# Expert rows loaded as exchanged 32x32 squares and turned by VectorE instead of TensorE

### Which function is being tuned?

```python
xn = layernorm(x)                                   # x: (2, 2048, 128)
x = x + mamba2(xn) + moe(xn)

def mamba2(u):                                      # 2 heads of 128, state 64, conv of 4 taps
    z, xBC, dt = split(u @ in_proj_w.T)             # 256, 384, 2
    xBC = silu(causal_conv(xBC, conv_w) + conv_b)
    y = scan(state = state * exp(dt * A) + dt * x * B,  y = state . C + D * x)
    yg = y * silu(z)
    return (yg * rsqrt(mean(yg * yg) + 1e-5) * norm_w) @ out_proj_w.T

def moe(xt):                                        # 4096 tokens, 8 experts, 2 for each token
    top_vals, top_idx = top_k(xt @ gate_w.T, 2)
    w = softmax(top_vals)
    for each token and each of its two experts e:
        out += w * (silu(xt @ w1[e].T) * (xt @ w2[e].T)) @ w3[e].T     # 128 -> 341 -> 128
```

### What does the change do?

- The rows of a block are no longer transposed by TensorE into PSUM and copied out by ScalarE. SyncE loads four blocks at a time into one of four buffers, by four DMAs, one for each 32 of the 128 columns: DMA j writes partitions 32j to 32j+31, and puts the 32x32 squares of the row blocks into exchanged places, in pieces of 32 floats (128 bytes; 512 such pieces for each block, where before a block was 128 pieces of 520 bytes). VectorE then transposes a block (128x128), which turns each square in its place. Two of the four buffers lie in the decay matrices' space, free after the last quad.
- A buffer is free once its four blocks are turned, not once their puts have landed. The gate weights and token numbers are loaded apart, into `meta`: for eight blocks first, for the other 64 in one DMA after the last output rows.
- The steps on VectorE that work out which puts must wait for the one before are cut into three pieces, placed among the first blocks; the wait for them moves from the first put to the second.
- On TensorE the last quad's output projection and squares now precede block 0. In the first part the first quad's projections precede the decay sums, on TensorE and on ScalarE, and one transposition of logits comes one step earlier.

```diff
+    S32 = 32
+    SUB = P // S32
+    G4 = 4
+    GROUPS = 4
+    R16 = G4 * GROUPS
...
+        meta = sb("meta", [P, LIST, 2])
...
-        xin = [carve([ROW]) for _ in range(R8)]
+        xin = [carve([G4 * SUB, S32]) for _ in range(2)]
...
-        m_in = sems("block_in", R8)
-        m_T, m_h1, m_h2, m_o = (sem(n) for n in ("rows_transposed", "h1_ready", "h2_ready", "expert_out_ready"))
+        m_in = sems("blocks_in", GROUPS)
+        m_first, m_meta = sem("first_block_meta_in"), sem("block_meta_in")
+        m_h1, m_h2, m_o = (sem(n) for n in ("h1_ready", "h2_ready", "expert_out_ready"))
+        in_rows = xin + [decay[:, G4 * P * k:G4 * P * k + G4 * P].rearrange("p (i c) -> p i c", c=S32) for k in range(2)]
+
...
+        sorted_g = sorted_rows.rearrange("(n p) r -> n p r", p=G4 * P)
...
-            def load_block(g, w):
+            def load_meta(lo, hi, done):
+                sp.dma_start(meta[:, lo:hi, :], sorted_v[lo:hi].rearrange("n p r -> p n r")[:, :, D:ROW]).then_inc(done, 16)
+
+            def load_blocks(g, w):
+
                 if from_(g, 1):
-                    sp.wait_ge(m_out[w], 16 * (g + 1))
-                j = R8 * g + w
-                sp.dma_start(xin[w], sorted_v[j]).then_inc(m_in[w], 16)
-
-            for w in range(R8):
-                load_block(0, w)
+                    sp.wait_ge(m_xg, R16 * (g - 1) + G4 * (w + 1))
+                src = sorted_g[GROUPS * g + w]
+                for j in range(SUB):
+                    sp.dma_start(in_rows[w][S32 * j:S32 * j + S32],
+                                 src[:, S32 * j:S32 * j + S32].rearrange("(m r) c -> r m c", r=S32)).then_inc(m_in[w], 16)
+
+            load_blocks(0, 0)
+            load_meta(0, R8, m_first)
+            load_blocks(0, 1)
+            sp.wait_ge(v_mT, QUADS)
+            load_blocks(0, 2)
             write_rows(QUADS - 2)
             write_rows(QUADS - 1)
-            rolled(sp, BLOCKS, R8, 0, R8, load_block, done=R8)
+            load_meta(R8, LIST, m_meta)
+            load_blocks(0, 3)
+            rolled(sp, LIST // G4, GROUPS, 0, GROUPS, load_blocks, done=GROUPS)
             results_out(sp)
...
+            bound = gp.to_reg(N - 1)
             gp.wait_ge(b_out, 16 * BATCH * QUADS)
-            gp.wait_ge(r_put, 1)
-
-
-            bound = gp.to_reg(N - 1)
             def put(j):
                 g, w = j // R8, j % R8
+                if j == 1:
+                    gp.wait_ge(r_put, 1)
                 if j >= 1:
                     before_ = gp.value_load(put_wait[0:1, j:j + 1], min_val=16, max_val=16 * (LIST // R8 + 1))
                     gp.wait_ge(m_out[(j - 2) % R8], landed(j - 2))
                     gp.wait_ge(m_out[(j - 1) % R8], before_)
                 gp.wait_ge(m_yo, j + 1)
-                gp.wait_ge(m_in[w], 16 * (g + 1))
+                if j == 0:
+                    gp.wait_ge(m_first, 16)
+                elif j == R8:
+                    gp.wait_ge(m_meta, 16)
                 gp.indirect_dma_start(
-                    out=token_rows, out_offset=bass.IndirectOffsetOnAxis(ap=xin[w][:, D + 1:D + 2].bitcast(U32), axis=0),
+                    out=token_rows, out_offset=bass.IndirectOffsetOnAxis(ap=meta[:, j, 1:2].bitcast(U32), axis=0),
                     in_=yo[w], in_offset=None, bounds_check=bound, oob_is_err=False,
                     compute_op=ALU.add).then_inc(m_out[w], 16)
...
+            evac_pre(0, 0, (0, 1))
+            exp_decay(0)
             exp_dt(1)
-            exp_decay(0)
-            exp_decay(1)
-            evac_pre(0, 0, (0,))
-            exp_decay(2)
-            evac_pre(0, 0, (1,))
-            exp_decay(3)
-            exp_decay(4)
+            for n in (1, 2, 3):
+                exp_decay(n)
             evac_pre(0, 0, (2,))
-            exp_decay(5)
+            for n in range(4, 8):
+                exp_decay(n)
             act.wait_ge(r_cum, 1)
             act.activation(ecum.rearrange("p r h -> p (r h)"), bank[3][:, 0:C2], ACT.Exp).then_inc(r_ecum, 1)
             act.activation(w_end[:, :, :].rearrange("p r h -> p (r h)"), bank[3][:, C2:2 * C2], ACT.Exp)
...
-            for n in (6, 7, 8):
+            for n in (8, 9, 10):
                 exp_decay(n)
             act.wait_ge(r_ecT, 1)
             act.activation(ecT[0:C2, :], bank[2][0:C2, 0:P], ACT.Copy).then_inc(r_ecS, 1)
-            for n in (9, 10, 11):
-                exp_decay(n)
+            exp_decay(11)
...
-            def evac_rows(i, w):
-                v = w % 2
-                act.wait_ge(m_T, i + 1)
-                if from_(i, 2):
-                    act.wait_ge(m_h2, i - 1)
-                act.activation(xg[v], bank[2][:, 0:P], ACT.Copy).then_inc(m_xg, 1)
-
-            evac_rows(0, 0)
+            act.wait_ge(m_first, 16)
             def moe(g, w):
...
-                if before(j + 1, BLOCKS):
-                    evac_rows(j + 1, w + 1)
                 if from_(j, 1):
                     o = (w - 1) % R8
                     act.wait_ge(m_o, j)
+                    if fixed(j) and j == R8 + 1:
+                        act.wait_ge(m_meta, 16)
                     if from_(j, R8 + 1):
                         act.wait_ge(m_out[o], 16 * (g + 1 if w >= 1 else g))
-                    act.activation(yo[o], bank[3][:, 0:D], ACT.Copy, scale=xin[o][:, D:D + 1]).then_inc(m_yo, 1)
-
-            moe(0, 0)
+                    act.activation(yo[o], bank[3][:, 0:D], ACT.Copy, scale=meta[:, bass.ds(j - 1, 1), 0]).then_inc(m_yo, 1)
+
             squares(QUADS - 1)
             copy_square_rows(QUADS - 1)
+            moe(0, 0)
             moe(0, 1)
...
-            def put_waits():
+            def meeting_blocks():
...
+
+            def opening_blocks():
+
+                at = meet[0][0:1]
                 link(ve_.tensor_tensor(be[0:1, :, 1:E], block_no[:, :].unsqueeze(2).to_broadcast([1, BLOCKS, E - 1]),
                                        at[:, 1:E].unsqueeze(1).to_broadcast([1, BLOCKS, E - 1]), ALU.is_equal))
+
+            def put_waits():
+
                 link(ve_.tensor_reduce(opens_j[0:1], be[0:1, :, 1:E], AX.X, ALU.max))
                 ve_.scalar_tensor_tensor(out=put_wait[:, 1:], in0=opens_j[0:1, 1:], scalar=16.0,
                                          in1=put_base[:, 0:BLOCKS - 1], op0=ALU.mult, op1=ALU.add).then_inc(r_put, 1)
...
-                j = R8 * g + w
+                j = R16 * g + w
                 if from_(j, 2):
                     ve_.wait_ge(m_o, j - 1)
                 ve_.tensor_copy(w3c[w % 2], w_exp[:, bass.ds(offs[w % 2] + 2 * HID, HC * D)]).then_inc(m_w3, 1)
+
+            def turn_rows(g, w):
+
+                j = R16 * g + w
+                ve_.wait_ge(m_in[w // G4], 16 * SUB * (g + 1))
+                if from_(j, 2):
+                    ve_.wait_ge(m_h2, j - 1)
+                k = SUB * (w % G4)
+                ve_.transpose(xg[w % 2], in_rows[w // G4][:, k:k + SUB, :].rearrange("p i c -> p (i c)")).then_inc(m_xg, 1)
             def first_weights():
...
-                j = R8 * g + w
+                j = R16 * g + w
                 if before(j, BLOCKS):
                     fetch(g, w)
                 if from_(j, 1):
                     activate(g, w)
+                if before(j + 1, BLOCKS):
+                    turn_rows(g if w < R16 - 1 else g + 1, (w + 1) % R16)
                 if before(j, BLOCKS):
                     fetch_w3(g, w)
             gate(QUADS - 1, 1)
+            turn_rows(0, 0)
+            turn_rows(0, 1)
+            meeting_blocks()
+            mean_square(QUADS - 1, 1)
             activate(0, 1)
+            turn_rows(0, 2)
             fetch_w3(0, 1)
+            fetch(0, 2)
+            add_input(QUADS - 1, 1)
+            activate(0, 2)
+            turn_rows(0, 3)
+            fetch_w3(0, 2)
+            opening_blocks()
+            moe(0, 3)
             put_waits()
-            mean_square(QUADS - 1, 1)
-            moe(0, 2)
-            add_input(QUADS - 1, 1)
-            moe(0, 3)
-            rolled(ve_, BLOCKS + 1, 4, 1, R8, moe, done=4)
+            rolled(ve_, BLOCKS + 1, 4, 1, R16, moe, done=4)
...
-                elif i == HALF + 2:
+                elif i == HALF + 1:
...
-            decay_sums(0)
-            decay_sums(1)
             project_conv(0, 0, 0)
-            decay_sums(2)
             project_conv(0, 0, 1)
-            decay_sums(3)
-            decay_sums(4)
+            for n in range(4):
+                decay_sums(n)
             project_conv(0, 0, 2)
-            decay_sums(5)
+            for n in range(4, 8):
+                decay_sums(n)
             cumulate()
-            for n in (6, 7, 8):
+            for n in (8, 9, 10):
                 decay_sums(n)
             turn_ecum()
-            for n in (9, 10, 11):
-                decay_sums(n)
+            decay_sums(11)
             count_routes()
...
-                if fixed(r) and r == QUADS - 1:
-                    pe.wait_ge(m_xg, 2)
-                else:
```

(20 more changed lines are left out.)

### What did one profiled run look like?

The page is one execution under the profiler, slowest core; times in us unless marked ns, Lnnn a source line. Parts: engine busy times, 40 slices in busy tenths (PEclk is TensorE's granted clock), DMA queues, the critical chain, the costliest instruction groups (busy, mean ns, idle before and its releaser), DMA issues.

```text
span 338.7 us, 8118 instructions
## 1 busy us (share of the span) xinstructions
PE 302.1 (89%) x2360; PEld 252.7 (75%) x2360; DVE 261.2 (77%) x626; ACT 177.4 (52%) x436; POOL 229.2 (68%) x208
## 2 busy tenths in 40 slices
PE   0677998789989999998998999999999999999991
PEld 0433444557666776866877999999999999999990
DVE  7958998997998999999588676666666666666750
ACT  2773869375683759476123444444444444444440
POOL 7774541778785767676311778877778787777873
PEclk9997999999997999999699999999999999999997
DMA  7999312142342314143221354554443445444430
GB/s 218 261 373 411 105 38 70 45 113 62 119 104 72 96 62 132 36 135 93 62 60 33 42 64 63 74 63 59 63 62 57 62 55 63 58 63 62 56 34 2
DMA packets 44646, 31.37 MB, mean 93 GB/s; under 512 B 6629, under 2 KB 41293, under 8 KB 44621
## 3 DMA queue, kind: packets, MB, share of 16 engines
q0 software_dynamic: 13568, 13.26, 21.3%
q1 hardware_dynamic: 28877, 16.77, 19.4%
q10 hardware_dynamic: 2176, 1.05, 1.1%
HBM read 13.59 MB, written 15.84 MB: 87 GB/s over the span
## 4 chain that ended last, share of the span: by engine, by line
PE 61%; DVE 22%; issue 5%; DMA 4%; ACT 2%; POOL 2%; SPq 1%; POOLq 1%; DVEq 0%
PE bank L1388 28%; PE bank L1419 14%; DVE work L806 8%; DMA work<-work 4%; PE bank L1263 3%; PE bank L1188 3%; PE bank L1378 2%; PE bank L1332 2%; PE bank L1316 2%; PE bank L1182 2%; POOL work L458 2%; ACT work L602 1%; PE bank L1351 1%; DVE work L845 1%; PE bank L1272 1%
## 5 line engine op out<-in xcount | busy, mean ns | idle before, releaser
L528 POOL DMA_INDIRECT out<-work x71 | 116.3, 1638 | 35.9 <-issue 24.5
L1388 PE MATMUL bank<-work 128*128 128x128 f32 x852 | 115.4, 276 | 2.0 <-DVE work L1023 1.6
L1388 PEld LDWEIGHTS bank<-work 128*128 128x128 f32 x852 | 106.4, 192 | 3.5 <-issue 2.1
L497 POOL DMA_INDIRECT sorted_rows<-rows,dest x64 | 70.1, 1095 | 29.7 <-issue 18.3
L1419 PE MATMUL bank<-xnT,work 128*128 128x128 f32 x426 | 59.3, 276 | 0.5 <-ACT work L724 0.5
L724 ACT ACTIVATE work<-bank,work 128x128 f32<-128x128 f32 x71 | 26.1, 367 | 57.3 <-PE bank L1419 57.3
L1116 DVE TENSOR_TENSOR work<-bank,work 128x384 f32<-128x384 f32 x71 | 39.5, 556 | 19.4 <-PE bank L1388 18.7
L1419 PEld LDWEIGHTS bank<-xnT,work 128*128 128x128 f32 x426 | 53.3, 192 | 0.7 <-issue 0.7
L806 DVE SCALAR_TENSOR_TENSOR work<-work,w_conv 128x512 f32<-128x512 f32 x72 | 53.1, 778 | 0.7
L1023 DVE COPY work<-w_exp 128x682 f32 x71 | 38.3, 539 | 17.7 <-issue 17.3
L716 ACT ACTIVATE work<-bank 128x384 f32<-128x384 f32 x71 | 34.8, 490 | 24.8 <-PE bank L1388 24.8
(11 more groups left out here) (167 smaller groups left out, 426.7 us busy)
## 6 DMA issues: line engine op xcount, KB each, us to landing
sorted_rows<-work POOLq DMA_DIRECT2D x9, 520.0 KB, 11.4
work<-sorted_rows SPq DMA_DIRECT2D x71, 65.0 KB, 2.0
work<-ecum_rows SPq DMA_DIRECT2D x16, 128.0 KB, 3.5
work<-work SPq DMA_DIRECT2D x16, 128.0 KB, 2.4
out<-acc SPq DMA_DIRECT2D x16, 128.0 KB
w_exp<-in_w1T SPq DMA_DIRECT2D x1, 1364.0 KB
w_exp<-in_w2T SPq DMA_DIRECT2D x1, 1364.0 KB
out<-work POOLq DMA_INDIRECT x71, 3.4
```

The lines of the kernel that those rows point to most:

```text
L497: gp.indirect_dma_start(out=sorted_rows, out_offset=bass.IndirectOffsetOnAxis(ap=dest[:, s, r:r + 1], axis=0), in_=rows[:, r, :], in_offse ...
L528: gp.indirect_dma_start(out=token_rows, out_offset=bass.IndirectOffsetOnAxis(ap=xin[w][:, D + 1:D + 2].bitcast(U32), axis=0), in_=yo[w], i ...
L1388: t = pe.matmul(to[:, P * k:P * k + P], weights[:, P * k:P * k + P], x, start=True, stop=True)
```

### What were the times without the change?

| | before |
|---|---|
| time, median of 3 | 340.98 us (339.49 to 341.68) |
| profiled execution | 340.43 us, span 338.7 us |
| TensorE matmul busy | 302.1 us (89%), 2360 instructions |
| VectorE busy | 261.2 us (77%) |
| GpSimd busy | 229.2 us (68%) |
| ScalarE busy | 177.4 us (52%) |
| chain that ended last | TensorE 61%, VectorE 22%, issue 5%, DMA 4% |

### Faster or slower?

New time over old: 0.9718, so faster.

The changed kernel takes 330.71 us (median of 4, 329.88 to 331.7) beside 340.24 us for the kernel before in the same comparison: a ratio of 0.9718, 95% interval 0.9667 to 0.9768, so 8 to 11 us less. The profiled executions have spans of 338.7 us before and 328.1 us after.

What follows compares the result with a forecast made beforehand. The prediction took TensorE to bound the third part, where the change acts most. Its sum was 341 - 7.9 (blocks) - 1 (between parts) - 0.5 (first part) + 2 (puts) = about 334 us, 8 times in 10 between 327 and 344.

Steps and rivals of the forecast that it cites:

- TensorE's place: Third part, blocks: without the transposition a block takes 2.00 us in place of 2.11 us, 7.9 us less over 71 blocks.
- VectorE would have room for the transposition: Third part: VectorE, busy 1.38 us of a block, takes 0.3 us more and stays below 2.0 us.
- The puts: Third part: put cycle of 2.14 us, as long as TensorE's, beside more load pieces; keeps about 2 us of the gain.
- the price of a piece of a row load: Loads' queue: 32 ns per packet; four times as many pieces raise the loads' share from 0.13 to roughly 0.5.
- The slower outcome that was named: Blocks: small pieces lengthen landings from 3.5 to 4.1 us, put cycle 2.25 us, 349 us; slower by over 1%: 0.17.
- the puts stand close behind TensorE: Third part: a put takes 1638 ns with 0.51 us idle before it, a 2.14 us cycle, as long as TensorE's.
- The new order of the first part: First part: the reorder gives 0 to 1 us, since VectorE is full there; 0.5 us in the sum.
- Between the stages: Between the parts: cut route steps and new order may give 1 to 3 us; counted 1 us, as block 0 leaves the gate wait.

### Why was the prediction right, and which terms were off?

Forecast were 334 us; the changed kernel takes 330.71 us, beside 340.24 us for the kernel before. The main cause is the place in TensorE's stream that each block of 128 rows no longer needs: it gives 7.4 of the 10.6 us by which the profiled execution of the changed kernel is ahead of that of the kernel before at its end. "Lead" below is this distance, taken at the same operation of both executions.

**TensorE's place, said to give 7.9 us: right, and the main cause.** Between 230 and 260 us TensorE was busy for all 30 us with 270 instructions, so a place was worth 0.111 us, and the transposition held one of 19 in a block. After the change a block takes 2.01 us in place of 2.12 us, and the lead grows by 7.4 us over the 67 blocks from block 3 to the end. With a transposition put back on TensorE that nobody waits for, the period was 2.12 us again, the time 337.01 us, and the span 335.5 in place of 328.1 us: 0.107 us for each of 69 blocks. The transposition's row showed 274 ns; its price was 0.11 us, because the next matmul starts 0.11 us after it and runs beside it.

**VectorE would have room for the transposition: right.** It was put below the 377 ns of a larger copy (128x384), at 0.3 us; it takes 0.30 us. VectorE is busy for 23.2 of the 30 us now. Its copy of an expert's third weight matrix has almost no idle time ahead of it any more (0.4 us over 71 blocks, 13.2 us before), but TensorE is still full (29.93 of 30 us).

**The puts (GpSimd's indirect DMAs that add a block's rows to the output) would keep about 2 us of the gain: wrong, they kept nothing.** The step that failed is the price of a piece of a row load. It took the 32 ns of a 520-byte packet for a piece of 128 bytes as well, which made the loads half of the DMA engines' time. A piece took 13.7 ns, the loads' share rose from 13.4% to 23.4%, and a put landed 3.3 us after its issue, where it had been 3.5 us. With the loads cut to an eighth from block 16 on the kernel took 330.27 us, no faster than the changed kernel's 330.71 us. In both kernels the last put starts 1.24 us after its rows are written, so nothing of the blocks' gain is lost at the end. The slower outcome that was named, landings at 4.1 us throughout, rested on the same price and did not come about; only the first put, beside the DMA that loads the gate weights and token numbers in 8-byte pieces, landed as late as 5.9 us.

**That the puts stand close behind TensorE: right, and it shows one step further on.** When block 0 was moved ahead of the last quad's output projection, the last output rows came 1.3 us earlier and the last put 0.5 us later: 330.1 us, nothing gained. In these traces a put took 1.54 us or more with 0.30 us or more ahead of it, and it waits for the landing two puts back. In the changed kernel the puts start up to 3.8 us behind the rows and catch up only at about block 56 of 71.

**The new order of the first part (projections ahead of the decay sums), said to give 0 to 1 us because VectorE is full there: too small.** Alone it gave 1.3 us (0.6 to 2.1). A full engine was taken as one that cannot become faster; but nine convolution taps of VectorE took 8.55 us beside six masks of GpSimd and 7.42 us when most of the masks had been done earlier. That the masks are what slowed the taps is read from the overlap, not tried. In the profiled execution of the whole change the lead at the scan's first step is 1.9 us, and 3.1 us at the last of the eight quads; with the new order alone it was 1.2 and 2.5 us in the profiled execution. What beyond the 1.3 us is the order's and what one execution's was not tried.

**Between the stages, said to give 1 us: about nothing.** The lead is 3.1 us at the last quad's decay product and 3.2 us at block 3. In between, the kernel before lost time on a projection of 3.79 us in a stretch at a granted clock of 0.55 (nearly all of it at the lower level, 1.2 GHz), which takes 2.05 us after; and the changed kernel lost about as much on the 3.3 us that TensorE waits for the last gate with no block 0 to fill them, and on its own stretch at a clock of 0.75. With block 0 in that wait the clock stayed at 1.00. Why the clock fell where it did was not tried.

The sum came out at 334 us, 3.3 us above the 330.7 us measured. Set beside the lead, it took off 2 us for puts that kept nothing and counted 0.5 us for the first part where the lead at the last quad is 3.1 us; against that it counted 1 us between the stages, which gave nothing, and 7.9 us for the blocks, which gave 7.4 us. That the last two errors made up for a part of the first two is luck.

### What carries over to other kernels?

In a stage where one engine is busy throughout, price an operation on it by the stretch divided by its instructions (here nearly all of one shape), not by the duration of its row, and move what another engine can do at the same time even if that engine needs longer for it (0.30 us on VectorE for 0.11 us on TensorE). Before counting on a second such gain, look how far the next chain lies behind: here the puts caught up at about block 56 of 71, and the next 1.3 us of TensorE's were already lost to them. A full engine may still be slowed by its neighbour, as VectorE's taps seem to be here: look at what runs beside its longest operations before writing its stretch off.

### What did the runs show of the hardware beyond that?

- A DMA piece of 128 bytes took 13.7 ns of an engine where a packet of 520 bytes took 32 ns: by time, smaller pieces cost less than in proportion to their number, here 1.7 times the share for four times the packets. In 181 to 185 us, where the same queue moved pieces of 8 bytes, 7596 packets made up 122.7% of 16 engines' time: about 10 ns each, so a piece of 8 bytes cost not much less than one of 128.
- Nine VectorE operations of 128x512 floats with two inputs in SBUF took 995 ns on average beside six GpSimd masks in the kernel before, and 869 ns beside two or three in the kernel with the new order of the first part alone.
